# First attention stage: probabilities times values in two sections instead of three, at other places of TensorE's order

### What is the reference?

```python
xn = _layernorm(x, axis=-1)
x = x + _L0_attn_ref(xn, ...) + _L0_ffn_ref(xn, ...)

def _L0_attn_ref(x, wq, wk, wv, wo):
    q = jnp.einsum('bsd,hed->bhse', x, wq)
    k = jnp.einsum('bsd,hed->bhse', x, wk)
    v = jnp.einsum('bsd,hed->bhse', x, wv)
    scores = jnp.einsum('bhse,bhte->bhst', q, k) / scale
    scores = jnp.where(causal_mask, NEG, scores)
    weights = jax.nn.softmax(scores, axis=-1)
    heads = jnp.einsum('bhst,bhte->bhse', weights, v)
    return concat @ wo.T
```

### What was edited?

The sections of a half are the groups of 128-key tiles in `KEY_TILES`: each half now has two instead of three. In TensorE's order the first section of the later half (V10-) stands behind S41 instead of T00, and the last one (V11-, formerly V12-) stands where it stood. In the earlier half V00 takes two key tiles and V01, formerly V02, still ends ahead of O1-. The counts that other engines wait for are renumbered.

```diff
-    KEY_TILES = (((0,), (1,), (2, 3)), ((0, 1), (2, 3), (4, 5, 6, 7)))
+    KEY_TILES = (((0, 1), (2, 3)), ((0, 1, 2, 3), (4, 5, 6, 7)))
     LARGE = TB // 2
-    TENSOR = """S00 S10 T62- Q0+ T63- S20 T70- S30 T71- T72- S40 T73- K0+ T00 V10- T10 T20 S41 S50 Q1+ T21 V11- T30
-        S51 K1+ S60 V12- S61 T31 T40 O0- S70 T41 W0+ T42 S71 T50 V00 W1+ T51 V01 T52 V02 O1- T60 T61"""
+    TENSOR = """S00 S10 T62- Q0+ T63- S20 T70- S30 T71- T72- S40 T73- K0+ T00 T10 T20 S41 V10- S50 Q1+ T21 T30
+        S51 K1+ S60 V11- S61 T31 T40 O0- S70 T41 W0+ T42 S71 T50 V00 W1+ T51 T52 V01 O1- T60 T61"""
...
-        def piece(p, h, j=2):
-            return START + 6 * p + 3 * h + j + 1
+        def piece(p, h, j=1):
+            return START + 4 * p + 2 * h + j + 1
```

### Where does the old version spend its time?

One profiled execution on the slowest core, in us unless ns is written; L12 is line 12 of the kernel. 1 busy time (PEld: TensorE's weight loads), 2 busy tenths in 40 slices (PEclk: granted clock), 3 DMA queues, 4 the chain that ended last, 5 costly groups with the idle time before them and its releaser, 6 DMA issues. The chain is left out here.

```text
span 1485.5 us, 33686 instructions; the slowest of 8 cores (1480.2 to 1485.5 us)
## 1 busy us (share of the span) xinstructions
PE 1295.7 (87%) x12884; PEld 978.1 (66%) x12884; DVE 1173.7 (79%) x1977; ACT 1100.4 (74%) x2096; POOL 750.2 (50%) x533
## 2 busy tenths in 40 slices
PE   4799999996789899989998999899989998659997
PEld 2555555564577677767776777677767777457776
DVE  3666666665788988898889888988898887448985
ACT  3788888883577777777778777777777777439983
POOL 3344444446555555545555555555555554045743
PEclk9999999999899999999999999999999999869998
DMA  4000000003522323323322332233222222040000
GB/s 129 11 1 8 8 8 8 3 3 89 101 58 58 86 73 73 73 64 96 72 63 55 103 72 57 60 100 73 58 69 58 58 58 58 9 146 1 1 2 4
DMA packets 214701, 79.04 MB, mean 53 GB/s; under 512 B 206736, under 2 KB 211088, under 8 KB 213392
## 3 DMA queue, kind: packets, MB, share of 16 engines
q1 hardware_dynamic: 214544, 76.90, 21.2%
HBM read 26.40 MB, written 0.13 MB: 18 GB/s over the span
## 5 line engine op out<-in xcount | busy, mean ns | idle before, releaser
L1315 POOL TENSOR_TENSOR b_t<-b_t 128x1024 f32<-128x1024 f32 x96 | 231.3, 2410 | 168.2 <-DVE b_t L1164 166.4
L541 POOL TENSOR_TENSOR a_prob<-a_prob,a_scale 128x1024 f32<-128x1024 f32 (+2 forms) x96 | 139.0, 1468 | 183.5 <-DVE a_scale L613 107.1
L1323 POOL TENSOR_TENSOR b_hat<-b_t,b_rn 128x1024 f32<-128x1024 f32 x96 | 180.9, 1906 | 96.9 <-DVE b_rn L1199 93.6
L873 PE MATMUL b_psC<-ident,b_prob 128*128 128x128 f32 x768 | 118.1, 276 | 52.3 <-DVE xbT L1219 35.9
L1017 ACT ACTIVATE b_KT<-b_psC 64x512 f32<-64x512 f32 x192 | 113.9, 593 | 44.3 <-PE b_psC L873 43.1
L873 PEld LDWEIGHTS b_psC<-ident,b_prob 128*128 128x128 f32 x768 | 87.1, 141 | 83.6 <-ACT b_prob L1007 53.0
L873 PE MATMUL b_psC<-ident,b_hat 128*128 128x128 f32 x768 | 114.1, 282 | 22.5 <-ACT b_hid L1080 8.5
L585 DVE TENSOR_REDUCE a_nmax<-a_psS 128x2 f32<-128x1024 f32 (+2 forms) x96 | 91.2, 956 | 46.8 <-PE a_psS L397 37.3
L873 PEld LDWEIGHTS b_psC<-ident,b_hat 128*128 128x128 f32 x768 | 85.4, 142 | 54.8 <-issue 40.5
L1002 ACT ACTIVATE b_probT<-b_psC 128x512 f32<-128x512 f32 x192 | 113.9, 594 | 8.3 <-PE b_psC L873 6.5
L488 ACT ACTIVATE a_prob<-a_psS,a_nmax 128x512 f32<-128x512 f32 (+2 forms) x192 | 110.2, 585 | 12.0 <-DVE a_nmax L585 11.4
(11 more groups left out here) (256 smaller groups left out, 3650.3 us busy)
## 6 DMA issues: line engine op xcount, KB each, us to landing
b_win<-b_v SPq DMA_DIRECT2D x288, 128.0 KB, 3.1
b_win<-b_v SPq DMA_DIRECT2D x192, 64.0 KB, 2.4
b_w_raw<-in_b_wqkv SPq DMA_DIRECT2D x5, 1536.0 KB, 7.3
b_wo<-in_b_wo SPq DMA_DIRECT2D x6, 512.0 KB, 4.5
l_w_gu<-in_e_gate_up SPq DMA_DIRECT2D x1, 2304.0 KB, 16.5
b_w<-in_b_w SPq DMA_DIRECT2D x6, 341.0 KB, 3.6
b_w_raw<-in_b_wqkv SPq DMA_DIRECT2D x3, 512.0 KB, 7.4
l_w<-in_c_wqkv SPq DMA_DIRECT2D x1, 1536.0 KB, 9.8
```

Of the source, the lines that this page charges most:

```text
L541: nc.gpsimd.tensor_tensor(x, x, spread(scale[:, i % 2, c, :], 2, n), ALU.mult).then_inc(norm_done, 1)
L873: last = nc.tensor.transpose(dst[:, j * P:(j + 1) * P], src(j), m.ident[:, :])
L1315: nc.gpsimd.tensor_tensor(t1[:, x, :], t1[:, x, :], t2[:, x, :], ALU.add).then_inc(add_done, 1)
L1323: nc.gpsimd.tensor_tensor(hat[:, u, 1 - x, :].rearrange("p (hp e f) -> p e hp f", e=2, f=DH), t1[:, x, :].rearrange("p (e hp f) -> p e hp ...
```

### How fast was the old version?

| what | value |
|---|---|
| time, median of 3 runs | 1486.32 us (1486.12 to 1534.54) |
| profiled execution, its own time | 1487.33 us |
| its span in the profile (slowest core) | 1485.5 us |
| spans of the 8 cores | 1480.2 to 1485.5 us |
| busy share TensorE / VectorE / ScalarE / GpSimd, whole span | 87% / 79% / 74% / 50% |
| busy of TensorE, 190 to 230 us (in the first attention stage) | 37.24 of 40.00 us, granted clock 1.00 |
| busy of ScalarE, same stretch | 33.84 us |
| busy of VectorE, same stretch | 27.63 us |

### What was expected?

It took the first attention stage as bound by TensorE's nearly full fixed order, with ScalarE close behind; 2.1 us in each of seven turns, about 15 us, gave 1501 us, slower by 1%, range 1489 to 1508 us.

### Did it help?

Slower: a run takes 1.1% more time than it did.

The kernel takes 1504.49 us (median of 4 runs, 1503.23 to 1506.63) against 1486.9 us for the kernel before; the ratio is 1.0106, 95% interval 1.0088 to 1.0124. That is slower by 1%, about 15.8 us, and inside 2%; the two medians as such lie 17.6 us apart, which is within that interval too. The profiled execution took 1503.33 us, its span is 1501.5 us, and the spans of the cores are 1495.4 to 1501.5 us.

A forecast was written before the change was run, and what follows sets the result against it.

The forecast's parts named there:

- No multiplication removed, only work moved: First attention stage: the change removes no multiplication; a step moved in TensorE's order counts only by what ScalarE waits for.
- The block was put at 3.88 us: Half of later queries: two sections of 1.94 us each become one block of about 3.88 us between S41 and S50.
- T10 would wait for the copy of transposed probabilities: TensorE's T10, no longer behind the first section, waits for copy X73, which ScalarE ends only near 202.2 us.
- ScalarE would stand about 2.1 us before it reads Q1 out: Q1 ends near 209.6 us; ScalarE was ready at 207.53 with 0.5 us of slack, so stands still about 2.1 us.
- The 0.40 us before S50: A TensorE wait before S50 in the profiled turn, which the forecast said can go, like 0.27 us before T30.
- the idle time foreseen for that place: The place freed by the section before T30 becomes idle time of TensorE, as T30 already waited for ScalarE's copy X20.
- Q1 as the route of the loss: Q1 behind the block delays ScalarE's read-out by about 2.1 us, and with it X20 and the exponentials of S50.
- 2.1 us in each of seven turns: The delay is passed on in each turn where the block meets the next pair's work, about 15 us in all.
- the route that was named: The loss passing through ScalarE's late read-out of projection Q1, about 2.1 us a turn.
- the sum of 15 us: Total loss forecast for the first attention stage: 2.1 us in each of seven turns.
- the way to 1482 us: ScalarE's later wait for VectorE swallows the 2.1 us; saved waits of 0.67 us a turn remain. No separate chance given.
- The merged earlier half was to end where it did and have no effect: Earlier half, also merged: nothing moves by more than 0.9 us and its last section ends where it did.

### Why the time came out as it did

In what follows a turn is the work on one pair of heads. S50 and S51 are the scores of query tile 5 against the first and the second half of the keys, T10 and T30 transposes of probabilities and Q1 a query projection for the next pair, all on TensorE. E50, the exponentials of S50, and the factors F5, which need VectorE's maxima of S50 and S51, run on ScalarE.

The main cause of the 1.06% (15.6 us more at the end of the first attention stage): one block of 3.65 us of probability-times-value products stands ahead of S50 and Q1 in TensorE's order, so that ScalarE reaches E50 2.03 us later in each of six turns, and in the last one 3.6 us later after its first scores. With the same block put behind S50 and Q1, E50 was on time, the six turns took as long as before (230.6 against 230.7 us at a granted clock of 1.00), and the kernel took 1.0045 times the time of before.

TensorE's matrix products start and complete in program order, as the Trainium skill states (PSUM — Partial Sum Buffer, Engine vs sequencer instructions). The trace agrees: the block began at 209.52 us and took 3.65 us, S50 followed at 213.10 and Q1 at 214.16, though the exponentials that S50 waits for had ended at 210.67 us.

The forecast was 1501 us; 1504.49 us lies inside its range. Point by point:

- No multiplication removed, only work moved: held. TensorE's busy time is 1295.5 us against 1295.7 us. The block was put at 3.88 us, twice a section, and took 3.65 us.
- T10 would wait for the copy of transposed probabilities, as the first section no longer fills that time: held, 1.08 us. It is part of how late the block ends, and by itself no loss: with S50 and Q1 ahead of the block the wait stayed at 1.09 us and the six turns were no longer than before. With the block back in the first section's place the wait went, and T10 itself was late: ScalarE waited 0.46 us for it, and the kernel took 1.0037 times the time of before.
- ScalarE would stand about 2.1 us before it reads Q1 out: held, it stood 1.93 us, and T30 came 2.03 us later in its turn. The 0.40 us before S50 vanished; the wait of T30 did not go but grew from 0.27 to 1.78 us, which is the idle time foreseen for that place.
- Q1 as the route of the loss: held in the six turns that have a Q1 behind the block. There the maximum of S50 was ready at 215.58 us, 1.44 us before E50 began; by it alone E50 would have come about 0.6 us late and not 2.03 (an estimate from these rows and from the 9.31 us after the projection K0 at which E50 begins before). That S50 behind the block is a route by itself was not foreseen. With Q1 alone put ahead of the block, ScalarE read it out on time, then E50 waited 2.79 us for the maximum of S50, and the stage lost 24.0 us; with S50 alone put ahead ScalarE waited 3.31 us for Q1 and the stage lost 24.2 us. In both the block began 2.3 us later than in the kernel after, since the step left ahead of it has a wait of its own.
- 2.1 us in each of seven turns: this is the step that fell short. The block stands in seven turns ahead of S50, but only six of them have a Q1 of a next pair. The six turns lost 1.82 us each, 10.9 us (241.6 against 230.7 us at a granted clock of 1.00). The last turn lost 3.1 us (46.5 against 43.4 us), and not by Q1: there E50 waited 4.12 us for the maximum of S50, and with S50 ahead of the block that turn lost 1.2 us, as S51 was still behind it. By the route that was named it would have lost nothing. The remaining 1.6 us go with twelve stretches at a granted clock of 0.50 on the eight cores, against three before, which no term foresaw; a turn with one took 1.2 to 1.6 us longer than the same turn on a core without. That the sum of 15 us came so near is partly luck, as these errors offset each other.
- That later waits would swallow the delay, the way to 1482 us: it did not happen. The wait for VectorE that was to do so stayed at 2.75 us, since VectorE's work behind it moved by the same 2 us. Lateness of TensorE alone was swallowed: with S50 and Q1 ahead, the next projection came 1.4 us late and the turn was no longer.
- The merged earlier half was to end where it did and have no effect. Alone it changed the time by a ratio of 1.0012 (0.9999 to 1.0025), but the output projection behind it starts 0.3 us earlier and each turn is 0.2 us shorter; so the 2.03 us by which E50 is late become 1.82 us a turn.

The 3.8 us that remain with S50 and Q1 ahead of the block do not lie in its six turns. In the last turn 1.2 us are lost, since S51 still stands behind the block and ScalarE waits 3.40 instead of 2.25 us for the maxima before F5. The rest goes with 23 stretches at a granted clock of 0.50 against three before. What stays open is whether that order of work makes the clock fall more often or only this execution did, as one execution of each kernel was profiled.

### What carries over to other kernels?

When engines with fixed orders feed each other, work moved in one order is priced by the first result behind it that another engine waits for, and then by the next such result too. Here taking one of S50 and Q1 out from behind the block made things worse and not better: the one taken out has a wait of its own, which moves the block and with it the other. Ask at each such step how much slack the engine that receives has (here 0.5 us at Q1): at a granted clock of 1.00, a section of 1.94 us in that place cost 0.3 us a turn, a block of 3.65 us 1.8 us, and the same block two steps later nothing. Count the turns in which the named step occurs, and look at the last one by itself: without the next pair's work it waits for something else. A long wait further down the chain is slack only if what ends it does not itself hang on the step that was delayed.

### What did the runs show of the hardware?

In these traces a VectorE operation on 128x2 elements takes nearly eight times as long beside GpSimd as elsewhere. In the kernel after, the smaller of two maxima, on VectorE, took 0.16 us in one place and 1.23 us in another of the same turn:

```profile
211.11 0.16 DVE L589 TENSOR_TENSOR a_least<-a_nmax 128x2 f32<-128x2 f32 x1
...
219.37 1.23 DVE L589 TENSOR_TENSOR a_least<-a_nmax 128x2 f32<-128x2 f32 x1
220.63 0.54 DVE L593 TENSOR_TENSOR a_diff<-a_least,a_nmax 128x4 f32<-128x4 f32 x1
```

The long one lies inside GpSimd's scaling of the probabilities, two operations in 2.46 us, of which the first took 1.89 us:

```profile
218.69 1.89 POOL L541 TENSOR_TENSOR a_prob<-a_prob,a_scale 128x1024 f32<-128x1024 f32 x1 [5.17 <-DVE a_scale L613]
```

The Trainium skill states (SBUF — State Buffer, Who interferes with whom) that a VectorE instruction with two inputs from SBUF contends with a GpSimd instruction that reads SBUF, that the port pair they share is an exclusive lock, and that the order of issue decides which of them blocks. The trace agrees as far as these rows go: the VectorE operation ends at 220.60 us, when GpSimd's first operation ends (220.58), and the one behind it at 221.17, when GpSimd's second one ends (221.15). Together they are part of ScalarE's wait of 2.75 us before the factors, in before and in after alike; no run here took the overlap away.
